# A twelve-layer state-space scan: remainders of C kept in PSUM, state ends copied in groups, fewer copies on VectorE

## What was changed

- `rest` writes its result back into the PSUM bank of dbc instead of into an SBUF tile (bc_rest, which is gone); `middle` and `low` read it there, and the bank is handed on after `low`, not after `rest`. The `pick` matmuls wait for that where dbc has the other bank.
- The ends of the states are copied four at a time (one instruction of 128x8 for each group of four steps, 768 of them) and not one at a time (128x2, 3072 of them).
- Of the 32 turned halves of a segment, VectorE copies 6 and ScalarE 26, where it had been 8 and 24.
- Both step tables have new numbers.

```diff
-def on_vector(w, v):
-    return v == 1 and w % 2 == 1
+def on_vector(k, w, v):
+    return v == 1 and (w == 3 or w == 1 and k % 2 == 0)
...
-        state = sb("state", [P, N, H2])
+        state = sb("state", [P, GROUPS, H2, 4])
...
                     elif kind == "pick":
                         q, k = int(name[-2]), int(name[-1])
-                        wait(pe, bc_done, SEGS * j + q + 1)
+                        if bank_of(j, par, f"dbc{q}") != bank:
+                            wait_freed(pe, j, par, f"dbc{q}")
...
-            def save_state(i, s):
-
-                q, n = divmod(s, N)
-                g = i * STEPS + s
+            def save_states(i, q, k):
+
                 end = T - 1 if q == 0 else 0
-                wait(act, scan_done, 2 * g + 2)
-                nc.scalar.activation(state[:, n, :], hE[:, slot_of(q, n // 4), :, end, n % 4],
+                wait(act, scan_done, 2 * (i * STEPS + N * q + 4 * k + 4))
+                nc.scalar.activation(state[:, k, :, :], hE[:, slot_of(q, k), :, end, :],
                                      ACT.Copy).then_inc(state_saved, 1)
...
-                if 2 <= s < N + 2 or 2 * N + 2 <= s < 3 * N + 2:
-                    save_state(i, s - 2)
+                if m % 4 == 1:
+                    _, qp, kp, _ = place(i, q, m, 5)
+                    if qp % 2 == 0:
+                        save_states(i, qp, kp)
...
                     if t == DO[f"middle{q}"]:
-                        wait_freed(act, j, par, f"dbc{q}")
-                        nc.scalar.activation(bc_hi[:, :], bc_rest[:, :], ACT.Copy).then_inc(mid_done, 1)
+                        wait(act, rest_done, SEGS * j + q + 1)
+                        nc.scalar.activation(bc_hi[:, :], psD[bank][0:96, :], ACT.Copy).then_inc(mid_done, 1)
...
                     if t == DO[f"rest{q}"]:
                         wait(dve, hi_done, SEGS * j + q + 1)
-                        wait(dve, bc_done, SEGS * j + q)
-                        dve.scalar_tensor_tensor(out=bc_rest[:, :], in0=bc_hi[:, :], scalar=neg_mask[0],
+                        dve.scalar_tensor_tensor(out=psD[bank][0:96, :], in0=bc_hi[:, :], scalar=neg_mask[0],
                                                  in1=psD[bank][0:96, :], op0=ALU.mult, op1=ALU.add
-                                                 ).then_inc(psd_free[bank], 1)
+                                                 ).then_inc(rest_done, 1)
                     if t == DO[f"low{q}"]:
                         wait(dve, mid_done, SEGS * j + q + 1)
                         wait_use(dve, j - 1, f"pick{q}{GROUPS - 1}")
                         dve.scalar_tensor_tensor(out=bc[:, q, :], in0=bc_hi[:, :], scalar=neg_mask[1],
-                                                 in1=bc_rest[:, :], op0=ALU.mult, op1=ALU.add
-                                                 ).then_inc(bc_done, 1)
+                                                 in1=psD[bank][0:96, :], op0=ALU.mult, op1=ALU.add
+                                                 ).then_inc(psd_free[bank], 1)
```

Of the tables, the entries of `low` move from steps 49, 65, 81, 102 to 46, 65, 78, 96, those of the last dbc stay at 93, and many others move by a few steps (one line of the table as an example):

```diff
-      "rest0": 45, "middle0": 46, "low0": 49, "pick00": 52, "pick01": 55, "pick02": 56, "pick03": 61, "conv10": 54,
...
+      "rest0": 45, "middle0": 46, "low0": 46, "pick00": 50, "pick01": 53, "pick02": 59, "pick03": 61, "conv10": 54,
```

More of the change, by code:

```diff
@@ L36 @@
 START = (TURN + 1, TURN + 3)
-ACT_HALVES = (0, 2, 3, 5)
 SLOTS = 3
@@ L52 @@
 W_COLS = W_A + H2 * N
-AT = {"bias0": 15, "bias1": 16, "mean0": 20, "var0": 26, "proj00": 31, "proj01": 33, "conv00": 36, "conv01": 37,
[6 rows of a table removed]
-DO = {"center0": 21, "square0": 23, "log0": 27, "rstd0": 28, "norm0": 30, "center1": 39, "square1": 41, "log1": 43,
[13 rows of a table removed]
+AT = {"bias0": 15, "bias1": 16, "mean0": 19, "var0": 27, "proj00": 31, "proj01": 34, "conv00": 36, "conv01": 37,
[6 rows of a table added]
+DO = {"center0": 21, "square0": 23, "log0": 28, "rstd0": 28, "norm0": 30, "center1": 39, "square1": 41, "log1": 43,
[13 rows of a table added]
 USES = sorted(AT, key=lambda name: (AT[name] % STEPS, -(AT[name] // STEPS)))
@@ L115, in nth_in_bank, with copies_before @@
     return j * (NU // 2) + first_number(name) // 2
-def on_vector(w, v):
-    return v == 1 and w % 2 == 1
+def on_vector(k, w, v):
+    return v == 1 and (w == 3 or w == 1 and k % 2 == 0)
+def copies_before(k, w, v, vector):
+    return sum(1 for at in range(8 * k + 2 * w + v) if on_vector(at // 8, at // 2 % 4, at % 2) == vector)
+ON_DVE = copies_before(GROUPS, 0, 0, True)
+ON_ACT = copies_before(GROUPS, 0, 0, False)
 def scan_layers(nc, x_in, w_all, const_in, x_dram):
@@ L159, in scan_layers @@
         bc_hi = sb("bc_hi", [96, T], BF16)
-        bc_rest = sb("bc_rest", [96, T])
         rows = sb("rows", [P, T])
@@ L194, in scan_layers @@
         mid_done = sem("mid_done")
-        bc_done = sem("bc_done")
+        rest_done = sem("rest_done")
         u_done = sem("u_done")
@@ L310, in pairs_before @@
             return 4 * groups_before(i, q, k) + w
-        def acts_before(i, q, k, w, v):
-            return 6 * groups_before(i, q, k) + ACT_HALVES[w] + v
         def wait_half(eng, i, q, k, w, v):
-            if on_vector(w, v):
-                wait(eng, hT_dve, 2 * groups_before(i, q, k) + w // 2 + 1)
+            if on_vector(k, w, v):
+                wait(eng, hT_dve, ON_DVE * (SEGS * i + q) + copies_before(k, w, v, True) + 1)
             else:
-                wait(eng, hT_act, acts_before(i, q, k, w, v) + 1)
+                wait(eng, hT_act, ON_ACT * (SEGS * i + q) + copies_before(k, w, v, False) + 1)
         def closed(i, c):
@@ L455, in weigh @@
                     wait_freed(pe, i, par, f"pick{q}{k}")
-                if on_vector(w, 1):
+                if on_vector(k, w, 1):
                     wait_half(pe, i, q, k, w, 0)
@@ L589, in _ @@
         def _(act):
-            def save_state(i, s):
-                q, n = divmod(s, N)
-                g = i * STEPS + s
+            def save_states(i, q, k):
                 end = T - 1 if q == 0 else 0
-                wait(act, scan_done, 2 * g + 2)
-                nc.scalar.activation(state[:, n, :], hE[:, slot_of(q, n // 4), :, end, n % 4],
+                wait(act, scan_done, 2 * (i * STEPS + N * q + 4 * k + 4))
+                nc.scalar.activation(state[:, k, :, :], hE[:, slot_of(q, k), :, end, :],
                                      ACT.Copy).then_inc(state_saved, 1)
             def copy_turned(i, q, k, w, v):
-                if on_vector(w, v) or not exists(i):
+                if on_vector(k, w, v) or not exists(i):
                     return
@@ L742, in dense @@
                         wait_use(act, j, f"dbc{q}")
-                        wait(act, bc_done, SEGS * j + q)
+                        if q:
+                            wait_freed(act, j, par, f"dbc{q - 1}")
+                        else:
+                            wait_freed(act, j - 1, 1 - par, f"dbc{SEGS - 1}")
                         nc.scalar.activation(bc_hi[:, :], psD[bank][0:96, :], ACT.Copy)
@@ L827, in copy_turned @@
             def copy_turned(i, q, k, w):
-                if not on_vector(w, 1) or not exists(i):
+                if not on_vector(k, w, 1) or not exists(i):
                     return
@@ L845, in step @@
                 if m % 4 == 0 and qp % 2 == 0:
-                    wait(dve, state_saved, ip * 2 * N + (qp // 2) * N + 4 * kp + 4)
-                elif q % 2:
-                    wait(dve, state_saved, i * 2 * N + (q // 2) * N + m + 1)
+                    wait(dve, state_saved, (ip * 2 + qp // 2) * GROUPS + kp + 1)
+                elif m % 4 == 0 and q % 2:
+                    wait(dve, state_saved, (i * 2 + q // 2) * GROUPS + m // 4 + 1)
                 out = hE[:, slot_of(q, m // 4), :, :, m % 4]
@@ L851, in step @@
                     wait(dve, dA_ready, 2 * g + 1 + h)
-                    initial = state[:, m, h:h + 1] if q % 2 else 0.0
+                    initial = state[:, m // 4, h, m % 4:m % 4 + 1] if q % 2 else 0.0
                     dve.tensor_tensor_scan(way(out[:, h, :]), way(psA[:, h, :]), way(du[:, s % 4, h, :]),
```

## What the kernel has to compute

```python
def _ssm(x, dbc_w, dtp_w, dtp_b, A_log, Dp):
    A = -jnp.exp(A_log)
    dbc = jnp.einsum('bld,ed->ble', x, dbc_w)
    delta, Bm, Cm = jnp.split(dbc, [DT_RANK, DT_RANK + D_STATE], axis=-1)
    delta = jax.nn.softplus(jnp.einsum('blr,dr->bld', delta, dtp_w) + dtp_b)
    dA = jnp.exp(delta[..., None] * A)
    dBu = delta[..., None] * Bm[:, :, None, :] * x[..., None]
    def step(h, inputs):
        dA_t, dBu_t, C_t = inputs
        h = dA_t * h + dBu_t
        y = jnp.einsum('bdn,bn->bd', h, C_t)
        return (h, y)
    ...
    return y + x * Dp

def _block(x, p):
    ...
    xn = (x - mu) / jnp.sqrt(var + LN_EPS) * ln_g + ln_b
    xp = jnp.einsum('bld,ed->ble', xn, pw) + pb
    z = jax.nn.silu(xp)
    xf = jax.nn.softplus(jnp.einsum('bld,ed->ble', xp, cfw) + cfb)
    x1 = _ssm(xf, dbcw, dtpw, dtpb, alog, dp)
    xr = xp[:, ::-1, :]
    xb = jax.nn.softplus(jnp.einsum('bld,ed->ble', xr, cbw) + cbb)
    x2 = _ssm(xb, dbcw, dtpw, dtpb, alog, dp)[:, ::-1, :]
    return x1 * z + x2 * z + skip
```

## Baseline

| what | before |
|---|---|
| time, median of 3 runs | 21158.07 us (21153.24 to 21170.78) |
| the profiled execution's own time | 21104.29 us |
| its span in the profile | 21102.5 us |
| busy: VectorE, ScalarE, GpSimd, TensorE | 89%, 86%, 86%, 84% of the span |
| mean granted clock of TensorE, share of full speed | 0.918 |

### Profiler output for the unedited kernel

One profiled execution on the slowest core, in us unless ns is written; L12 is line 12 of the kernel. 1 busy time (PEld: TensorE's weight loads), 2 busy tenths in 40 slices (PEclk: granted clock), 3 DMA queues, 4 the chain that ended last, 5 costly groups with the idle time before them and its releaser, 6 DMA issues. The chain is left out here.

```text
span 21102.5 us, 421276 instructions
## 1 busy us (share of the span) xinstructions
PE 17677.0 (84%) x118569; PEld 9521.5 (45%) x118569; DVE 18763.1 (89%) x18471; ACT 18137.8 (86%) x32981; POOL 18078.2 (86%) x7684
## 2 busy tenths in 40 slices
PE   7888888888888888888888888888888888888886
PEld 3444444444444444444444444444444444444443
DVE  7898989888898988989889888889888888989897
ACT  7888888888888888888888888888888888888885
POOL 7888888888888888888888888888888888888884
PEclk9999999998999999999899999999999999999998
DMA  3333333333333333333333333333333333333332
GB/s 106 97 101 101 99 100 98 99 101 99 97 99 100 98 97 101 99 96 99 101 99 99 100 100 96 99 100 99 98 100 98 97 99 101 99 99 100 98 99 89
DMA packets 1078240, 2087.97 MB, mean 99 GB/s; under 512 B 118160, under 2 KB 118560, under 8 KB 1062688
## 3 DMA queue, kind: packets, MB, share of 16 engines
q1 hardware_dynamic: 1075616, 2057.47, 31.0%
HBM read 1935.32 MB, written 130.08 MB: 98 GB/s over the span
## 5 line engine op out<-in xcount | busy, mean ns | idle before, releaser
L786 POOL TENSOR_TENSOR du<-u,bB 128x1024 f32<-128x1024 f32 x6144 | 14551.1, 2398 | 1216.4 <-DVE hE L853 762.5
L432 PE MATMUL psT<-const,hE 128*128 128x128 f32 x49152 | 8307.2, 302 | 2755.0 <-ACT hT L606 1493.1
L646 ACT ACTIVATE psA<-delta,negA 128x512 f32<-128x512 f32 x12288 | 8604.0, 700 | 2015.1 <-DVE hE L853 1939.7
L432 PEld LDWEIGHTS psT<-const,hE 128*128 128x128 f32 x49152 | 5793.5, 150 | 7555.3 <-ACT hT L606 3380.0
L853 DVE TENSOR_TENSOR_SCAN hE<-psA,state,du 128x512 f32<-128x512 f32 x6144 | 7622.0, 1273 | 1023.9 <-ACT psA L646 770.4
L853 DVE TENSOR_TENSOR_SCAN hE<-psA,du 128x512 f32<-128x512 f32 x6144 | 7266.5, 1212 | 1070.5 <-ACT psA L646 496.8
L606 ACT ACTIVATE hT<-psT 128x512 f32<-128x512 f32 x9216 | 5489.4, 596 | 252.7 <-PE psT L432 246.8
L460 PE MATMUL psY<-hT,pick 128*32 128x256 f32 x49152 | 4208.8, 416 | 179.7 <-issue 147.5
L460 PEld LDWEIGHTS psY<-hT,pick 128*32 128x32 f32 x49152 | 994.7, 111 | 2914.4 <-issue 2093.2
L834 DVE TENSOR_SCALAR hT<-psT 128x512 f32<-128x512 f32 x3072 | 2049.0, 667 | 54.1 <-PE psT L432 51.5
L815 POOL TENSOR_TENSOR delta<-delta,a_dt 128x1024 f32<-128x1024 f32 x384 | 910.9, 2372 | 1004.3 <-ACT a_dt L738 1004.3
(11 more groups left out here) (122 smaller groups left out, 13960.3 us busy)
## 6 DMA issues: line engine op xcount, KB each, us to landing
bB<-b_rows SPq DMA_DIRECT2D x6144, 256.0 KB, 3.3
w<-w_in SPq DMA_DIRECT2D x96, 1047.0 KB, 5.0
xc<-x_layers SPq DMA_DIRECT2D x192, 512.0 KB, 4.4
x_res<-x_layers SPq DMA_DIRECT2D x192, 512.0 KB, 4.0
x_layers<-x_res SPq DMA_DIRECT2D x192, 512.0 KB, 3.7
b_rows<-rows SPq DMA_DIRECT2D x384, 32.0 KB, 2.9
x_layers<-x_in SPq DMA_DIRECT2D x16, 512.0 KB, 16.1
image<-x_layers SPq DMA_DIRECT2D x8, 1024.0 KB, 13.8
```

What stands on the lines that cost most here:

```text
L432: return pe.matmul(out, data, ident, start=start, stop=stop, is_transpose=True, skip_group_check=True)
L646: nc.scalar.activation(psA[:, h, :], delta[:, q % 2, h, :], ACT.Exp, scale=negA[par][:, h, n:n + 1]).then_inc(dA_ready, 1)
L786: nc.gpsimd.tensor_tensor(du[:, s % 4, :, :], u[:, q % 2, :, :], bB[:, ring, :].unsqueeze(1).broadcast_to([P, H2, T]), ALU.mult).then_inc( ...
```

## A guess before measuring

VectorE was taken to bound the kernel, busy 18763.1 of 21102.5 us. Of 578 + 512 = 1090 us off it, about 60%, 650 us, comes through: 21158 - 650 = 20508, say 20510 us, 8 times in 10 between 20200 and 20950.

## On the chip

The edit saved 2.7% of the run time.

| | before | after |
|---|---|---|
| time, median of 4 runs | 21155.65 us (21133.8 to 21170.78) | 20566.95 us (20541.07 to 20583.25) |
| ratio | | 0.9729, 95% interval 0.9713 to 0.9744 |
| span of the profiled execution | 21102.5 us | 20568.5 us |

The account below looks back on a forecast made before the run.

Parts of the forecast that it names:

- 578 us from `low`: VectorE's `low`, 384 instructions averaging 2224 ns: each falls to the shortest, 719 ns, saving 578 us.
- 512 us of copies off VectorE: Two of eight VectorE copies of a segment leave it: 768 x 0.667 = 512 us.
- the writing of the remainder to PSUM as neutral: VectorE's `rest`: writing its result to PSUM was taken to cost or save nothing.
- 1090: VectorE's busy time: `low` and copies together take off 1090 us, leaving about 17670 us.
- ScalarE was to stay near 18120: ScalarE: 458 us more for moved copies, 477 less for state copies; becomes the busiest, level with GpSimd.
- the even segments gain by the grouped state copies: ScalarE's saving from 3072 to 768 state copies, 477 us, falls in the even segments.
- the odd ones pay 229 us: Moved copies fall in all segments, so odd ones get 192 x 2 x 0.596 = 229 us more of ScalarE.
- I let about 60% of the 1090 us through, 650 us, and give nothing to the new tables: Whole span: three engines near 18000 us wait for one another, so 650 us of VectorE's saving arrives; tables 0.
- the prediction's way to the other side: dbc bank held until `low`, copies queued behind exponentials: TensorE, then scans late; about 21390 us; slower by over 0.2%: 0.06.

## Looking back

### Why the prediction was right, and where its reasons were not

**Sizes of the terms.** The prediction took 578 us from `low`, VectorE's last step in the split of C into three parts, because its long durations were a wait beside GpSimd that one PSUM operand ends. Right: it fell from 2224 to 720 ns, by 577 us. It took 512 us of copies off VectorE: 2049.0 to 1535.0, so 514. It took the writing of the remainder to PSUM as neutral: 718 and 726 ns for one, so right. VectorE's busy time still fell by only 981 us and not 1090. Busy time counts overlapping neighbours once: a copy of 0.65 us is followed by the next scan 0.59 us after its start, which makes some 50 us over 768 copies; the rest of the difference isn't taken apart. ScalarE was to stay near 18120 and stands at 18150 us, but by luck: the moved copies were to add 458 us and the grouped state copies to take 477, and in ScalarE's busy time they add 304 and take 201 (each of the two put back alone in the changed kernel), while the new tables and the PSUM operand take another 87. The prediction also had the even segments gain by the grouped state copies and the odd ones pay 229 us for the moved ones. By these two parts, added to the new tables and the PSUM operand, the even segments 0 and 2 did get shorter, by 0.4 and 1.1 us an item. The payment isn't seen: the odd ones got longer by 0.17 and 0.08, some 24 us in all, and runs of one kernel differ by as much.

**The mis-stated step: "I let about 60% of the 1090 us through, 650 us, and give nothing to the new tables".** The number came out (589 us measured) by luck, for a wrong reason. Time does not follow VectorE's load here. With VectorE given 410 us of copies back, the changed kernel is 0.23 points of the ratio slower, about 50 us. With the kernel before and only the remainder in PSUM, VectorE loses 503 us and the time is 0.2% longer. With all of the change but the PSUM operand, VectorE is as busy as before the change and the time is 2.2% longer. And the new tables, given nothing, decide whether the PSUM operand gains at all.

**Main cause.** Most of the gain, 1.9 of 2.7 points, comes from `low` no longer standing still for GpSimd, which its operand in PSUM ends, and this pays only with the new step tables. Neither does it alone:

| ratio to the kernel before | remainder in SBUF | remainder in PSUM |
|---|---|---|
| old tables | 1 | 1.0024 |
| new tables | 1.0148 | 0.9809 |

With the new tables the PSUM operand is worth 3.4 points, about 715 us, and `low` gave back 948.3 - 276.0 = 672 us: nearly one for one (the 715 have about 70 us either way). In the changed kernel with only the remainder put back into SBUF, the time grew by 1047 us and `low` by 1029. An added instruction with both inputs in SBUF took 3620 ns on average, and `low` right behind it, of the same size with one input in PSUM, 733. While `low` waits, the scans stop, and behind them the exponentials and GpSimd too: with the remainder back in SBUF, ScalarE's waits for scans rose from 1243.5 to 1974.2 us, GpSimd's from 952.4 to 1905.2, and TensorE's for VectorE's copies from 481.7 to 1636.2. TensorE's granted clock was lower too where `low` stood still, 0.899 against 0.912 with the new tables alone and 0.884 against 0.910 in the changed kernel; what part of the loss that is, no run separates. With the old tables the same PSUM operand saved 6.0 us of `low` per item (an item is one layer of one image, 64 steps of scans), and TensorE waited 10.7 us per item for the bank (1025 us over 96 items; before it had waited 91 us for `rest` and none for `low`). The step that the stall had filled, number 49, shrank from 7.70 to 3.28 us, but step 16 grew from 2.96 to 5.74 and segment 2 (steps 32 to 47) by 2.5 us. So the prediction's way to the other side, a bank held until `low` that makes TensorE late, is seen in the trace. With the new tables TensorE's waits for `low` are 318 us and the gain arrives. That the new tables earn it by shortening this wait isn't shown: with the old tables and the longest part of the wait gone, 729 us, the ratio stayed at 1.0042.

**The other two parts.** Together the moved copies and the grouped state copies take 0.9809 to 0.9729, 0.8 points. Either one alone takes it to 0.975, and the second adds a quarter of a point. They trade VectorE's load for ScalarE's and ScalarE's for nothing. That either one relieves the pair, as neither engine alone sets the time, is my reading of these ratios; their intervals, 0.2 points either way, only just set them apart from the whole change.

**What the tables cost.** The new tables are not better in themselves: alone they cost 1.5%. One place is visible in the changed kernel, in GpSimd's timeline:

```profile
8615.90 2.35 POOL L792 TENSOR_TENSOR du<-u,bB 128x1024 f32<-128x1024 f32 x1
8626.27 4.69 POOL L792 TENSOR_TENSOR du<-u,bB 128x1024 f32<-128x1024 f32 x2 [8.02 <-DMA bB<-b_rows]
```

GpSimd waits there for rows of B, as it does about once per item (1033 us in all, 124 waits), and VectorE's next scan waits 3.28 us for GpSimd. SyncE issues these loads in one queue with the load of xc, which waits for the matmuls of the projection; the waits of that queue, after and then before:

```profile
SPq L348 <- PE psD L541: 1115.9, 96, 23.7
```

```profile
SPq L346 <- PE psD L539: 716.7, 96, 23.7
```

That this queue is what holds up the rows is read from the traces; no kernel was run to show it.

**What stays open.** Which entries of the tables are needed, and by what they let the gain through. With the old tables, moving the third segment's dbc (the product that holds the bank) and its followers two steps earlier ended TensorE's wait of 729 us for the bank. The matmuls that spread C waited in its place (303 us), and the ratio was 1.0042. These runs don't say which other entries it takes.

### What to carry to other kernels

An instruction of VectorE whose durations spread widely may be waiting inside itself, and no view of waits lists it. Look at its shortest and longest duration beside GpSimd's timeline; if it has two inputs in SBUF and its long instances end right behind GpSimd's instructions, put one of the inputs into PSUM. A buffer that is thereby held longer moves the wait to whoever wants it next, so the order of the uses has to be arranged with it, and the two be tried together: each alone lost here, by 0.2 and 1.5%. With four engines 84 to 89% busy, one engine's busy time didn't tell what the change is worth; a stretch in which one stopped the others did.

### What the runs showed that was not expected

- `low` stood still longer than one GpSimd instruction. In one instance of the kernel before, a GpSimd instruction takes about 2.35 us and `low` 5.61: two more that followed the running one without a gap went ahead of it, and with the remainder in SBUF and the new tables `low` took up to 8.6 us, through as many as four. The Trainium skill, "SBUF — State Buffer", section "SBUF: two separate sides", says of the port pair shared by VectorE and GpSimd that whichever starts first has it for the whole instruction. By that rule a wait would end with the GpSimd instruction that was running, at most 2.4 us later; in the kernel before, 82 of the 242 instances of `low` that began while GpSimd ran saw two or three of its instructions end before they ended themselves. The two differ, and the measurement decides.
- Grouping 3072 state copies of 2 columns into 768 of 8 columns left the duration of one nearly alone (medians 197 and 194 ns), so what one costs hardly depends on its columns at this size.
- The same instruction costs 2224, 2470 or 3400 ns on average in three kernels that leave it as it is and change only the work around it: the kernel before, the same with the new tables, and the changed kernel with the remainder in SBUF.
